# Graph attention, pass over the edges: consecutive edges across the partitions instead of along each, key rows from a contiguous block and a one-hot product instead of a gather

## The diff under test

Now 128 consecutive edges lie across the partitions in one step, 416 steps in all. Since the edges are sorted by target, the targets of a step are neighbours: k rows are stored packed (only nodes with edges come first, by an indirect scatter), and a step loads the 128 rows that begin at its first target with one ordinary DMA, whose row number SyncE reads from a tile. A one-hot matrix hot[edge, local target], made by VectorE and transposed by TensorE, spreads these rows to the edges by a product. The maximum over a segment takes two scans of the transposed scores (64 rows of 8 steps x 8 heads, 128 edges), one onward and one backward. The weighted values and the exponentials are added up per local target by a second one-hot product, its result is copied by ScalarE and stored, one row of 272 floats per local target. Before the pass `StepOrder.fill` turns the edge data by way of DRAM, transposes and products, and `attention_rows` takes the place of the general projection. `attention_collect` chains the targets that lie across steps with scans over the 416 steps, stores that table and gathers from it in a second row of 25 gathers. The gathers of q and v stay, at 512 floats each. All other layers are as before.

```diff
@@ -2311,367 +2311,739 @@
...
-def attention_pass(nc, env, order, qv_table, k_table, states, tail, spare):
...
+MANY = 3
...
+    def fill(self, nc, env, order, flat, window_table, k_rows):
...
+                    sp.dma_start(flats[0].rearrange("(p t) -> p t", t=STEPS), order.keep[:]).then_inc(filed, 16)
+                    sp.wait_ge(ready, 1)
+                    sp.dma_start(flats[1].rearrange("(p t) -> p t", t=STEPS), source_f[:]).then_inc(filed, 16)
+                    sp.wait_ge(filed, 32)
+                    for a in range(2):
+                        sp.dma_start(bulk(rows[a][:, 0:whole], MANY), flats[a][0:whole * P].rearrange("(k r q) -> r k q", k=MANY, r=P)
+                                     ).then_inc(loaded[a], 16)
...
+                    nc.tensor.matmul(env.bank[2][:, 0:STEPS], env.after[:], inner[:], start=True, stop=False)
+                    nc.tensor.matmul(env.bank[2][:, 0:STEPS], env.ident[:], inner[:], start=False, stop=True)
+                    nc.tensor.matmul(env.bank[5][:, 0:STEPS], shifted[:, 1:], self.first[:], start=True, stop=True).then_inc(summed, 1)
...
+                    nc.vector.tensor_tensor(out=self.window[:], in0=total[:], in1=env.bank[4][:, 0:STEPS], op=ALU.add).then_inc(settled, 1)
...
+def attention_rows(nc, env, x, weights, bias, scale, steps, qv_table, k_rows):
...
+                def scatter(a):
+                    pool.wait_ge(k_made, a + 1)
+                    pool.indirect_dma_start(out=k_rows, out_offset=bass.IndirectOffsetOnAxis(ap=steps.place[:, a:a + 1], axis=0),
+                                            in_=staged_k[a % 2][:], in_offset=None).then_inc(k_stored[a % 2], 16)
...
+def attention_pass(nc, env, steps, qv_table, k_rows, window_table, states, ahead, spare):
...
+        index, qv = ring("index", FEW, RING, I32), ring("qv", FEW * PAIR, RING)
+        near, hot = ring("near", FEW * D, 2), ring("hot", FEW * P, RING)
+        weighed_rows, mark = ring("weighed_rows", FEW * ROW, 2), ring("mark", 2 * heads, 2)
...
+            @block.gpsimd
+            def _(pool):
+                def gather(g, b, i):
                     pool.wait_ge(indexed, g + 1)
                     pool.sem_inc(held, 1)
                     for u in range(FEW):
                         pool.indirect_dma_start(
...
+                            out=qv[b][:, u * PAIR:(u + 1) * PAIR], out_offset=None, in_=qv_table,
                             in_offset=bass.IndirectOffsetOnAxis(ap=index[b][:, u:u + 1], axis=0)).then_inc(gathered[b], 16)
...
+                over_groups(pool, gather)
+                for a in range(TILES):
+                    pool.indirect_dma_start(out=ahead[:, a:a + 1], out_offset=None, in_=window_table,
+                                            in_offset=bass.IndirectOffsetOnAxis(ap=steps.step_in[:, a:a + 1], axis=0)).then_inc(looked, 16)
...
+            @block.sync
+            def _(sp):
+                def fetch(g, h):
+                    for u in range(FEW):
+                        row = sp.value_load(steps.window[0:1, bass.ds(g * FEW + u, 1)], min_val=0, max_val=ROWS - 1)
+                        sp.dma_start(near[h][:, u * D:(u + 1) * D], k_rows[bass.ds(row, P), :]).then_inc(windowed[h], 16)
+                blocks = states.rearrange("(l u) d -> l (u d)", u=STEPS)
+                def store(g, h):
+                    sp.wait_ge(kept, (g + 1) * FEW)
+                    sp.sem_inc(held, 1)
+                    sp.dma_start(blocks[:, bass.ds(g * (FEW * ROW), FEW * ROW)], staged[h]).then_inc(stored[h], 16)
...
+            @block.tensor
...
+                def turn_hot(g, b):
...
+                            last = nc.tensor.transpose(env.bank[4 + s][:, j * P:(j + 1) * P], hot[b % RING][:, u * P:(u + 1) * P], env.ident[:])
+                        last.then_inc(hot_up, 1)
+                def expand(g, b, k, i):
...
+                        u = 2 * k + j
+                        last = nc.tensor.matmul(env.bank[k % 2][:, j * D:(j + 1) * D], hot_turned[h][:, u * P:(u + 1) * P],
+                                                near[h][:, u * D:(u + 1) * D], start=True, stop=True)
+                    last.then_inc(expanded, 1)
+                def sum_up(g, b, k):
...
+                    for j in range(2):
+                        u = 2 * k + j
+                        if u >= 2 or at_least(g, 1):
+                            pe.wait_ge(kept, FEW * g + u - 1)
+                            pe.sem_inc(held, 1)
+                        nc.tensor.matmul(env.bank[2 + j][:, 0:ROW], hot[b % RING][:, u * P:(u + 1) * P],
+                                         weighed_rows[b % 2][:, u * ROW:(u + 1) * ROW], start=True, stop=True).then_inc(summed, 1)
+                def turn_scores(g, b):
...
+                    for s in range(2):
+                        last = nc.tensor.transpose(env.bank[6][0:heads, (s + 1) * P:(s + 2) * P], mark[b % 2][:, s * heads:(s + 1) * heads], env.ident[:])
...
+                    nc.tensor.transpose(env.bank[6][0:heads, 0:P], score[b % 2][:], env.ident[:]).then_inc(score_up, 1)
+                def turn_back(g, b):
...
+                    nc.tensor.transpose(env.bank[7][:, 0:heads], backward[0:heads, :], env.ident[0:heads, 0:heads]).then_inc(scan_back, 1)
+                def do(g, b, i):
+                    for k in range(4):
+                        expand(g, b, k, i)
+                        if k and at_least(g, 1):
+                            sum_up(g - 1, b - 1, k - 1)
+                    if at_least(g, 1):
+                        sum_up(g - 1, b - 1, 3)
+                    if below(g, GROUPS_T - 1):
+                        turn_hot(g + 1, b + 1)
+                    turn_scores(g, b)
...
+            @block.scalar
+            def _(act):
+                def keep_hot(g, b):
...
+                def raise_scores(g, b):
+                    act.wait_ge(differed, g + 1)
+                    act.sem_inc(held, 1)
+                    nc.scalar.activation(by_step(weighed_rows[b % 2][:], ROW)[:, :, D:D + HEADS], by_step(power[:], HEADS), ACT.Exp).then_inc(raised, 1)
+                def keep_sums(g, b, i):
+                    h = b % 2
+                    for u in range(FEW):
...
+                        nc.scalar.copy(staged[h][:, u * ROW:(u + 1) * ROW], env.bank[2 + u % 2][:, 0:ROW]).then_inc(kept, 1)
+                def do(g, b, i):
+                    if at_least(g, 1):
+                        keep_sums(g - 1, b - 1, i)
+                    if below(g, GROUPS_T - 1):
+                        keep_hot(g + 1, b + 1)
+                        spread_mark(g + 1, b + 1)
+                    keep_marks(g, b)
+                    raise_scores(g, b)
...
             @block.vector
...
+                def make_hot(g, b):
...
+                    nc.vector.tensor_tensor(out=by_step(hot[b % RING][:], P), in0=env.iota_p[:].unsqueeze(1).broadcast_to([P, FEW, P]),
+                                            in1=steps.local[:, bass.ds(g * FEW, FEW)].unsqueeze(2).broadcast_to([P, FEW, P]),
+                                            op=ALU.is_equal).then_inc(hot_made, 1)
+                def multiply(g, b, k, i):
...
+                    q = by_step(qv[b][:, 2 * k * PAIR:2 * (k + 1) * PAIR], PAIR, 2)[:, :, 0:D]
+                    nc.vector.tensor_tensor(out=q, in0=q, in1=by_step(env.bank[k % 2][:], D, 2), op=ALU.mult).then_inc(multiplied, 1)
+                def weigh(g, b, k):
...
+                    out = by_step(weighed_rows[b % 2][:, 2 * k * ROW:2 * (k + 1) * ROW], ROW, 2)
+                    value = by_step(qv[b % RING][:, 2 * k * PAIR:2 * (k + 1) * PAIR], PAIR, 2)[:, :, D:]
+                    nc.vector.tensor_tensor(
+                        out=out[:, :, 0:D].rearrange("p u (h d) -> p u h d", h=HEADS), in0=value.rearrange("p u (h d) -> p u h d", h=HEADS),
+                        in1=out[:, :, D:D + HEADS].unsqueeze(3).broadcast_to([P, 2, HEADS, DH]), op=ALU.mult).then_inc(weighed, 1)
+                def add_scores(g, b):
...
+                    nc.vector.tensor_reduce(out=by_step(score[b % 2][:], HEADS),
+                                            in_=by_step(qv[b][:], PAIR)[:, :, 0:D].rearrange("p u (h d) -> p u h d", h=HEADS),
+                                            axis=AX.X, op=ALU.add).then_inc(scored, 1)
+                def scan(g, b):
...
+                    up = env.bank[6][0:heads, 0:P]
+                    nc.vector.tensor_tensor_scan(out=onward[0:heads, :], data0=mark_turned[0:heads, 0:P], data1=up, initial=NEG,
+                                                 op0=ALU.add, op1=ALU.max).then_inc(scanned, 1)
+                    dve.wait_ge(scanned, 2 * g + 1)
+                    dve.sem_inc(held, 1)
+                    nc.vector.tensor_tensor_scan(out=backward[0:heads, ::-1], data0=mark_turned[0:heads, P:][:, ::-1], data1=onward[0:heads, ::-1],
+                                                 initial=NEG, op0=ALU.add, op1=ALU.max).then_inc(scanned, 1)
+                def exponents(g, b):
...
```

(208 more changed lines are left out.)

559 lines of the change are left out of this document (369 added, 190 removed).

## What the kernel has to compute

```python
h = layernorm(x, ln_attn_g, ln_attn_b)                      # x (3125, 256)
qkv = (h @ Wqkv + bqkv).reshape(n, 3, 8, 32)
q = qkv[:, 0] * 256 ** -0.5;  k = qkv[:, 1];  v = qkv[:, 2]
scores = einsum('ehd,ehd->eh', q[src], k[dst])              # 53,125 edges x 8 heads
m = segment_max(scores, dst)
e = exp(scores - m[dst])
s = segment_sum(e, dst)
agg = segment_sum((v[src] * (e / s[dst])[:, :, None]).reshape(-1, 256), dst)
x = x + agg                                                 # then layernorm, GELU block, residual
```

## Baseline

| what | value |
|---|---|
| time, median of 3 (lowest, highest) | 7136.56 us (7126.43, 7139.59) |
| the profiled execution, its span | 7128.72 us, 7127.0 us |
| busy share: TensorE, VectorE, ScalarE, GpSimd | 35%, 57%, 22%, 51% |
| granted TensorE clock, mean over the span | 0.664 of full speed |
| q, k and v rows (projection) | about 5516 to 5600 us of the span |
| attention pass | 5600 us (first gather) to about 6808 us (last product by the weights) |
| `attention_collect` | about 6808 to 6880 us |

### Its profile

One profiled execution on the slowest core, in us unless ns is written; L12 is line 12 of the kernel. 1 busy time (PEld: TensorE's weight loads), 2 busy tenths in 40 slices (PEclk: granted clock), 3 DMA queues, 4 the chain that ended last, 5 costly groups with the idle time before them and its releaser, 6 DMA issues. The chain is left out here.

```text
span 7127.0 us, 70146 instructions
## 1 busy us (share of the span) xinstructions
PE 2465.0 (35%) x10688; PEld 1392.0 (20%) x10714; DVE 4064.9 (57%) x10627; ACT 1532.5 (22%) x3929; POOL 3651.3 (51%) x3557
## 2 busy tenths in 40 slices
PE   4477000445566666980006950011001300000038
PEld 3333000322243333440003420001000300000025
DVE  8997454477757765443335444354445466666661
ACT  1165000122236652113332113320001000000011
POOL 0000577477657760017761037755774477777720
PEclk9999555755587887995558975555555755555569
DMA  0001455466545541336653336643663465655610
GB/s 3 0 0 41 156 192 197 133 204 206 187 135 188 187 166 48 153 122 205 210 196 110 153 136 209 210 140 134 208 207 110 149 190 188 190 185 187 190 63 18
DMA packets 334787, 1052.51 MB, mean 148 GB/s; under 512 B 72272, under 2 KB 107632, under 8 KB 288080
## 3 DMA queue, kind: packets, MB, share of 16 engines
q0 software_dynamic: 181456, 515.80, 24.7%
q1 hardware_dynamic: 153216, 535.47, 19.3%
HBM read 534.80 MB, written 516.19 MB: 147 GB/s over the span
## 5 line engine op out<-in xcount | busy, mean ns | idle before, releaser
L940 POOL DMA_INDIRECT rows<-typed_table,index x832 | 813.0, 977 | 1185.6 <-DVE index L964 932.8
L940 POOL DMA_INDIRECT out_of<-table,index x936 | 970.5, 1037 | 465.1 <-issue 283.9
L979 DVE SCALAR_TENSOR_TENSOR state<-state,by_target_keep,rows 128x256 f32<-128x256 f32 x1248 | 604.9, 485 | 950.1 <-ACT rows L958 544.7
L940 POOL DMA_INDIRECT rows<-table,index x728 | 730.5, 1003 | 317.9 <-issue 221.5
L2211 PE MATMUL bank<-weights,out_of 128*128 128x512 f32 x1600 | 698.8, 595 | 26.6 <-DVE weights L2259 26.6
L979 DVE SCALAR_TENSOR_TENSOR y<-y,by_source_anew,out_of 128x256 f32<-128x256 f32 x897 | 435.9, 486 | 294.9 <-DMA out_of<-table,index 196.6
L1109 PE MATMUL bank<-ident,tail 128*128 128x128 f32 x6 | 2.0, 433 | 1658.2 <-PEq L74 1658.2
L2355 POOL DMA_INDIRECT qv<-qv_table,index x416 | 495.3, 1191 | 143.7 <-issue 126.4
L958 ACT ACTIVATE rows<-rows,by_target_weight 128x256 f32<-128x256 f32 x832 | 343.1, 494 | 753.8 <-DMA rows<-typed_table,index 753.8
L2358 POOL DMA_INDIRECT k<-k_table,index x416 | 433.2, 1041 | 126.8 <-issue 126.8
L1739 PE MATMUL bank<-x,marks 128*128 128x416 f16 x1664 | 395.4, 410 | 218.0 <-ACT marks L1753 218.0
(11 more groups left out here) (438 smaller groups left out, 6513.9 us busy)
## 6 DMA issues: line engine op xcount, KB each, us to landing
states<-state SPq DMA_DIRECT2D x195, 1024.0 KB, 4.3
states<-y SPq DMA_DIRECT2D x117, 1024.0 KB, 4.5
typed_table<-staged SPq DMA_DIRECT2D x400, 256.0 KB, 2.0
wide_states<-y SPq DMA_DIRECT2D x26, 1088.0 KB, 5.6
wide_states<-state SPq DMA_DIRECT2D x26, 1088.0 KB, 5.6
out_of<-table,index POOLq DMA_INDIRECT x936, 2.9
rows<-typed_table,index POOLq DMA_INDIRECT x832, 2.9
rows<-table,index POOLq DMA_INDIRECT x728, 2.9
```

Source lines behind the costliest of these rows:

```text
L940: pool.indirect_dma_start(out=rows[h][:, u * D:(u + 1) * D], out_offset=None, in_=table, in_offset=bass.IndirectOffsetOnAxis(ap=index[h][: ...
L979: nc.vector.scalar_tensor_tensor(out=state[h][:, u * D:(u + 1) * D], in0=before, scalar=marks[:, bass.ds(g * GROUP + u, 1)], in1=rows[h][: ...
```

## Forecast, written ahead of the run

The prediction took GpSimd's back-to-back gathers as the bound before, and 14.5 us a group (755 us) for the new pass: 7136.6 - 453 + 70 = 6754, rounded to 6760 us, 8 times in 10 between 6620 and 6970.

## Measured

The kernel now needs 4.1% less time.

The changed kernel takes 6832.93 us (median of four, 6829.43 to 6842.98) against 7131.5 us before (median of four): a ratio of 0.9585, 95% interval 0.9567 to 0.9602, 298.6 us less.

A forecast was written before the change was run, and what follows sets the result against it.

The forecast's parts named there:

- the term for the waits across engines: In the pass: scores, transpose, scans, transpose back and next group's first product wait on one another, about 3 us a group.
- The main cause: In the pass before, GpSimd issues 832 gathers back to back, 1.42 us each; the change removes the 416 of k.
- GpSimd after the change: In the pass, the other 416 gathers take about 622 us, 12.0 us a group; GpSimd no longer sets the pace alone.
- The bytes as a floor: In the pass, bytes hardly change as k rows still come; 59% of 1,208 us is a floor of about 710 us.
- VectorE's work: In the pass, multiplications, weighings, reduction, one-hot matrix, scans and small operations take VectorE about 10.5 us a group.
- TensorE's work: In the pass, 16 float32 products at up to 0.6 us and 12 transposes take 10 to 12 us a group.
- Given back: Added time: about 40 us turning edge data, 5 for scatters of k, about 25 for a second row of gathers.
- The danger named: In the pass, SyncE's 416 ordered loads at 3 us each: pass 1,250 us, kernel about 7,250 us; chance of slower 0.06.

## Review

### Why the prediction was right, and where its sum was off

The forecast was 6760 us, faster by 377 us, in a range of 6620 to 6970. The change brought 298.6 us, to 6832.93. The direction, the cause and the range were right; the pass was expected to get 453 us shorter and got 351.3 us shorter, and the term for the waits across engines was too small. (The sum itself gives 6754; it was rounded up to 6760.)

**The main cause: half of GpSimd's gathers are gone.** Before, GpSimd issued 16 indirect DMAs a group back to back, about 1.42 us each, and VectorE idled 434.0 us until k rows arrived. The forecast took this as the bound. In the kernel before with only the k rows fetched by an ordinary load, one per group and with the same bytes (but always the same rows, so it prices the issues and does not give the scores), the time fell from 7135.76 to 6718.83 us and VectorE was busy 591 of 600 us. That alone is more than the change gained. The page of the Trainium skill "DMA: Bandwidth & Descriptors", section "SWDGE vs HWDGE vs iDMA", says that descriptors of GpSimd's DMAs are written by software and those of SyncE's by hardware. No trace here shows who writes them. What the traces show is the price of an issue: in that run SyncE's issue of a load of 1 MB took 0.37 us, and in the kernel before GpSimd took 1.04 us on average for 128 KB of k rows and 1.19 us for 260 KB of q and v rows.

**GpSimd after the change: right that it no longer sets the pace, its time too high.** The forecast gave 622 us for the remaining gathers. They took 410.6 us and 118.6 us between them, 529 us, as one took 0.99 us instead of 1.19; GpSimd waited another 287.1 us for indices. With half of the gathers left out, the pass took 866.9 us instead of 867.1.

**The bytes as a floor: right to leave aside.** The forecast put the floor at 710 us. The DMA share of 0.75 over 867.1 us is 650 us of work, and the changed kernel with half of its gathers left out was not faster.

**VectorE's work: right.** Forecast 10.5 us a group. The groups of the pass add up to 540 us, 10.4 a group.

**TensorE's work: at the upper end.** Forecast 10 to 12 us a group; in the 867.1 us of the pass TensorE was busy 618.3, which is 11.9 a group. The forecast took a float32 product at up to 0.6 us; 832 of them took 291.3 + 265.4 us, 0.67 each, partly at the low clock.

**The step that failed: the waits on top.** The forecast added about 3 us a group, an estimate without a row of its own, for scores, transpose, scans, transpose back and first product, and came to 14.5 us a group and a pass shorter by 453 us. It became 16.7 us, and the pass shorter by 351.3. TensorE idled 78.9 + 80.0 us before the two transposes, which is indeed 3.1 us a group, but it idled 4.8 us a group in all. The term left out the waits between the products (48.3 us before the sums, two thirds of it for ScalarE's copies, and 32.4 us before the spread of k rows, together 1.6 us a group), and also what the idling does to the products behind it. In a group read closely TensorE was busy for 0.98 of 4.3 us, the granted clock fell from 1.00 to 0.50, and the next eight product records took 0.47 us each instead of 0.26, just where VectorE had nothing else to do. When useless products filled the gap, the clock stayed at 1.00 and the kernel took 6772.03 us, 61 us less, or 1.2 us a group. How the excess over 14.5 us divides between longer waits and the clock was not measured apart. The Trainium skill says of this in "TensorE: Matmul & The Clock Gate", section "What's actually happening": "the default state is throttled, and activity releases the throttle"; the traces agree, with a granted clock of 0.50 in the pass before, where TensorE was idle, and of 1.00 in the changed kernel's pass once the gaps were filled.

TensorE, VectorE and ScalarE so wait for each other in a ring, group by group. One link of it was avoidable, and the forecast hadn't looked for it: the transpose of the scores stood behind ScalarE's copies of the next one-hot matrix. With the copy of the marks, which the scans need, put ahead of them the kernel took 6707.34 us and the pass 14.4 us a group. With the next group's first product issued ahead of the transpose back it took 6756.47 us. Either order, with the same work, shortens the pass, by 81 and by 117 us. So the ring of waits sets the new pace, with the clock that goes with it (0.93 and 0.95 in these two runs instead of 0.83), and not the amount of work of any engine.

**Given back: about right in sum.** The forecast had 45 us for the turning of the edge data and the scatters of k, and the traces show 25.0. It had 25 us for the second row of gathers in the collection, and they show 31.2. Together 56 us against 70.

**The danger named: not there.** The strongest way to be slower was SyncE, which reads a row number and issues a load 416 times, at 3 us each. A group's eight take 9.7 to 10.2 us, about 1.2 each, and SyncE then waits 266.4 us in all for ScalarE. TensorE waited 9.1 us for these loads.

### What to carry to other kernels

When an engine that only issues transfers sets the pace, first try what is left if its issues are fewer and nothing else changes; here that step alone, with fixed rows in place of the right ones, brought 417 us. The new arithmetic, which is what lets an ordinary load bring the right rows, cost 114 us of this again. When work moves to several engines, add up not only each engine's work but one full round of a group in the order of the program, with every copy that an engine makes ahead of the one that is waited for. Idle stretches of TensorE in such a round also slow the products behind them, so the round has to be priced at the clock that the idling leaves.

### What the runs showed of the hardware

Useless work on TensorE made the kernel faster: 11 products more in each group, 2.8 us of TensorE's time put where it had idled, and 61 us less in all, with the granted clock at 1.00 instead of 0.83 over 600 us of the pass. And a DMA share of 0.84 to 1.08 over most of a group was no bound: VectorE waited only 13.1 us in the whole pass for gathers, and with half of them left out, at a mean share of 0.58 instead of 0.75, the pass took the same time. Here a high share in a window tells that transfers are under way, not that anyone waits for them.
